# Attention in a six-layer kernel: loop begun on half a stack, second batch prepared inside it, ten identity products ahead of the first scores

### Which function is being tuned?

```python
x = x + attn(_layernorm(x))
# attn, for 2 batches of 1024 rows, 16 heads of 8:
kqv = x @ W_kqv.T
k, q, v = jnp.split(kqv, 3, axis=2)            # then to heads
q = q * cos + _rotate_half(q) * sin
k = k * cos + _rotate_half(k) * sin
q = w_q * q / (norm(q) * 8 ** -0.5 + 1e-6)
k = w_k * k / (norm(k) * 8 ** -0.5 + 1e-6)
att = softmax(causal(q @ k.T / sqrt(8)))
y = (att @ v) @ W_proj.T
```

### What was edited?

The loop no longer waits for all eight pieces. It waits for the four pieces of batch 0 and all v, then runs ten 128 x 128 identity products, then the first scores. The first group of heads is loaded in two halves: the first half of the rows as soon as pieces 0 and 1 are in DRAM, and the other half after pieces 2 and 3; steps 0 and 1 of the loop (four fills) use the first half alone. In batch 0's preparation VectorE no longer rotates tiles of batch 1 in between, and ScalarE copies batch 1's k and q out of PSUM unrotated. Batch 1's rotation runs on VectorE after batch 0's last piece; its squares move from ScalarE to GpSimd; its root is computed on VectorE by a guess and three Newton steps; and its normalisation, turning over and splitting are done on TensorE and VectorE between units 0 to 4 of the loop. Batch 1's stacks are waited for by group of heads. (`LATE`, `TURN_AFTER` and the calls below; the branch for unbounded scores is changed too, and its flag decides whether it runs.)

```diff
+        LATE = (2, 4)
+        TURN_AFTER = [ENDS[u] + n for u in LATE for n in (0, 2)]
...
SyncE
+                        if n == 2:
+                            sp.wait_ge(*at("scr_half", i, 16 * 2 * len(SAME)))
+                            sp.wait_ge(sem("lanes"), 16 * 2 * B)
+                            load_stack(0, 0, slice(0, HALF))
+                    sp.wait_ge(*at("scr", i, 16 * len(SAME) * (4 * b + 2)))
                     for hg in range(NHG):
...
+                        load_stack(b, hg, slice(HALF if (b, hg) == (0, 0) else T * b, T * (b + 1)))
GpSimd
+                def squared(t):
+                    rotated(t)
...
+                    nc.gpsimd.tensor_tensor(sq[1][:, t % 2, :], kq(t), kq(t), ALU.mult).then_inc(sem("sq", i), 1)
...
+                for t in range(TB):
+                    rotated(t)
+                for t in range(TB, TB + 6):
+                    squared(t)
+                t = TB + 6
+                for s_ in range(len(STEPS)):
                     if masked(s_):
+                        causal(s_)
+                        if t < NT:
+                            squared(t)
+                            t += 1
VectorE
+                def newton_step():
+                    link(nc.vector.tensor_tensor(power, rough, rough, ALU.mult))
+                    link(nc.vector.scalar_tensor_tensor(out=power, in0=power, scalar=0.5 / AD, in1=ss[1], op0=ALU.mult, op1=ALU.mult))
+                    link(nc.vector.scalar_tensor_tensor(out=rough, in0=power, scalar=-1.5, in1=rough, op0=ALU.add, op1=ALU.mult))
...
+                def late_parts(n):
+                    parts, ts, k = parts_of(n)
+                    dve.wait_ge(*at("kqT", i, n + 1))
+                    nc.vector.tensor_scalar(parts[:, 0, ts], turned(n), attw[:, AW_NWT + k:AW_NWT + k + 1], None, ALU.mult
+                                            ).then_inc(sem("part1", i), 1)
+                    rest_of(n)
+                    dve.wait_ge(*at("rest", i, n + 1))
+                    nc.vector.tensor_copy(parts[:, 1, ts], rest[1][:, n % 2, :]).then_inc(sem("part2", i), 1)
+                    third_part(n)
...
+                for t in range(TB, TB + 6):
+                    rope(t)
+                    if t > TB + 1:
+                        square_sums(t - 2)
...
+                def between(u):
+                    if u == 0:
+                        square_sums(NT - 2)
+                        square_sums(NT - 1)
+                        dve.wait_ge(*at("ss", i, NT))
+                        newton_guess()
+                    elif u == 1:
+                        for _ in range(3):
+                            newton_step()
+                        newton_root()
+                        normalise(1)
+                    elif u in LATE:
+                        late_parts(4 + 2 * LATE.index(u))
+                        late_parts(5 + 2 * LATE.index(u))
ScalarE
+                def unrotated(t):
+                    act.wait_ge(*at("kqvp", i, t + 1))
+                    nc.scalar.activation(kq(t), ps[:, 4 + t % 4, 0:2 * D], ACT.Copy)
+                    values(t)
...
-                act.wait_ge(*at("split", i, 2 * NC))
+                act.wait_ge(*at("split", i, 4))
TensorE
-                pe.wait_ge(*at("split", i, 2 * NC))
+                pe.wait_ge(*at("split", i, 4))
+                pe.wait_ge(*at("Va", i, NT))
                 pe.wait_ge(sem("warm"), 4)
+                keep_busy(7, 10)
...
+                            if n == 0 and FILL * k + x == 0:
+                                pe.wait_ge(sem(stacked(0, 0), i), 16 * 2)
+                            elif n == 0 and FILL * k + x == FIRST_BANK[s_] and (s_ == 2 or STEPS[s_ - 1][0:2] != (b, hg)):
+                                assert s_ == 2 or STEPS[s_][0:2] != (0, 0)
                                 stack_landed(b, hg)
...
+                    if 0 in kts and u - 2 in LATE:
+                        pe.wait_ge(*at("rest", i, 6 + 2 * LATE.index(u - 2)))
...
+                    if s_ in TURN_AFTER:
+                        kq_transposes(4 + TURN_AFTER.index(s_))
```

More of the change, by code:

```diff
@@ L193, in build @@
         nulltok = sb("nulltok", [P, D])
-        ARENA = 33 * 1024 + 512
+        ARENA = 33 * 1024 + 544
         arena_at = nc.sbuf_base
@@ L261, in build @@
         head = [("Qs", AH // 2 * B * T // 2), ("Ks", AH // 2 * B * T // 2), ("V", NT * (AH + 1) * VW)]
-        v = carve(head + [("kq", NT * 2 * D), ("rot", 2 * 2 * D), ("sq", 2 * 2 * D), ("rest", 2 * HALF),
-                          ("parts0", 3 * T), ("parts1", 3 * T), ("ss", NT * 32), ("rr", NT * 32)])
+        late = [("rot1", 2 * 2 * D), ("sq1", 2 * 2 * D), ("rest1", 2 * HALF), ("parts1", 3 * T), ("ss1", TB * 32)]
+        loop = [("P", 3 * HG * HALF), ("yq", 2 * HALF), ("yn", QC * HALF), ("rc", 2 * 16)]
+        size = lambda views: sum(words for _, words in views)
+        v = carve(head + [("kq", TB * 2 * D), ("rot0", 2 * 2 * D), ("sq0", 2 * 2 * D), ("rest0", 2 * HALF),
+                          ("parts0", 3 * T), ("ss0", TB * 32), ("rr0", TB * 32)])
+        assert carve.at["rr0"] + TB * 32 <= size(head + loop)
+        general = [("tmp", 2 * P), ("mx", 3 * TB * AH), ("msp", 3 * T // 2), ("mrest", T)]
+        v |= carve(head + loop + general)
+        v |= carve(head + loop + late)
         Qs = v["Qs"].bitcast(BF16).rearrange("p (h t) -> p h t", h=AH // 2)
@@ L267, in build @@
         Va = v["V"].rearrange("p (t c) -> p t c", t=NT)
-        kq = v["kq"].rearrange("p (t c) -> p t c", t=NT)
-        rot = v["rot"].rearrange("p (i c) -> p i c", i=2)
-        sq = v["sq"].rearrange("p (i c) -> p i c", i=2)
+        KQ = [x.rearrange("p (t c) -> p t c", t=TB) for x in (v["kq"], XT[:, :])]
+        kq = lambda t: KQ[t // TB][:, t % TB, :]
+        rot = [v[f"rot{b}"].rearrange("p (i c) -> p i c", i=2) for b in range(B)]
+        sq = [v[f"sq{b}"].rearrange("p (i c) -> p i c", i=2) for b in range(B)]
         split = [v[f"parts{b}"].bitcast(BF16).rearrange("p (k c t) -> p k c t", k=2, c=3) for b in range(B)]
[L273 to L277, removed]
+        rest = [v[f"rest{b}"].rearrange("p (i c) -> p i c", i=2) for b in range(B)]
+        ss = [v[f"ss{b}"].rearrange("p (t h) -> p t h", t=TB) for b in range(B)]
+        root_of, rough, power = (v["rest1"][:, TB * 32 * n:TB * 32 * (n + 1)].rearrange("p (t h) -> p t h", t=TB) for n in range(3))
+        rr = [v["rr0"].rearrange("p (t h) -> p t h", t=TB), root_of]
         Pa = v["P"].rearrange("p (i q) -> p i q", q=HALF)
@@ L280, in build @@
         yn = v["yn"].rearrange("p (i q) -> p i q", i=QC)
-        YT = v["YT"]
+        YT = XT
         tmp = v["tmp"].rearrange("p (i q) -> p i q", i=2)
@@ L349, in build @@
         ORDER = ((0, (0,)), (0, (1, 3)), (1, (0,)), (1, (1,)), (0, (2,)), (1, (6,)), (1, (4,)), (1, (2,)), (1, (5, 7)), (1, (3,)))
+        assert ORDER[0][0] == ORDER[1][0] == 0
         assert sorted((qc, kt) for qc, kts in ORDER for kt in kts) == [(qc, kt) for qc in range(QC) for kt in range(4 * qc + 4)]
@@ L376, in build @@
         AP_BANK = [6 + u % 2 for u in ADD_AT]
+        LATE = (2, 4)
+        TURN_AFTER = [ENDS[u] + n for u in LATE for n in (0, 2)]
         assert ENDS[ADD_AT[0]] < ENDS[ADD_AT[0] + 1] and UNIT[-1] == UNITS
[L379 removed]
+        stacked = lambda b, hg: f"stack_{hg}"
         block = ctx.enter_context(nc.Block())
@@ L407, in attn, with load_stack @@
             def attn(i):
+                def load_stack(b, hg, ts):
+                    pair = slice(HG // 2 * hg, HG // 2 * (hg + 1))
+                    for k, dst in enumerate((Qs, Ks)):
+                        src = scr[k].rearrange("(h r d) m t -> (r d m) h t", r=2, d=AD)
+                        sp.dma_start(dst[:, pair, ts], src[:, pair, ts]).then_inc(sem(stacked(b, hg), i), 16)
                 if i:
                     sp.wait_ge(*x_of(i, NC - 1))
+                sp.wait_ge(sem("once"), 3)
+                unbounded = sp.value_load(flag[0:1, 0:1], min_val=0, max_val=1)
                 for b in range(B):
@@ L424, in attn @@
                             sp.wait_ge(sem("branched", i), 1)
[L425 to L434, removed]
+                        load_stack(b, hg, slice(HALF if (b, hg) == (0, 0) else T * b, T * (b + 1)))
+                    with sp.If(unbounded > 0):
                         sp.wait_ge(*at("mx", i, 2 * b + 2))
@@ L574, in attn, with rotated @@
                     pool.wait_ge(*x_of(i, NC - 1))
-                for t in range(NT):
+                def rotated(t):
                     pool.wait_ge(*at("roped", i, t + 1))
-                    nc.gpsimd.tensor_tensor(kq[:, t, :], kq[:, t, :], rot[:, t % 2, :], ALU.add).then_inc(sem("kq", i), 1)
-                for s_, (b, hg, qc, kts, last_) in enumerate(STEPS):
-                    if masked(s_):
[L582 to L591, removed]
+                    nc.gpsimd.tensor_tensor(kq(t), kq(t), rot[t // TB][:, t % 2, :], ALU.add).then_inc(sem("kq", i), 1)
@@ new lines, in squared, with causal @@
```

(163 more changed lines are left out.)

8 lines of the change are left out of this document (2 added, 6 removed).

### What did one profiled run look like?

The page is one execution under the profiler, slowest core; times in us unless marked ns, Lnnn a source line. Parts: engine busy times, 40 slices in busy tenths (PEclk is TensorE's granted clock), DMA queues, the critical chain, the costliest instruction groups (busy, mean ns, idle before and its releaser), DMA issues.

```text
span 789.7 us, 13275 instructions
## 1 busy us (share of the span) xinstructions
PE 625.1 (79%) x4658; PEld 464.6 (59%) x4658; DVE 450.9 (57%) x1411; ACT 428.8 (54%) x815; POOL 318.1 (40%) x416
## 2 busy tenths in 40 slices
PE   6789786479999994288795799999459668999990
PEld 3666683222222222176595699999447667999980
DVE  7865759831132117876758255556458763555572
ACT  5565424589999997156426344344234553434450
POOL 1152443213232322071524557756340055776553
PEclk9799999579999998599997599999869869999996
DMA  8220000678000000020002766668300047667654
GB/s 329 105 110 1 1 2 0 214 239 295 4 2 1 2 1 1 0 110 1 1 8 55 267 195 195 209 209 217 109 23 1 2 129 277 199 201 223 173 161 167
DMA packets 36470, 87.61 MB, mean 111 GB/s; under 512 B 5168, under 2 KB 20144, under 8 KB 35376
## 3 DMA queue, kind: packets, MB, share of 16 engines
q1 hardware_dynamic: 31280, 76.13, 29.0%
q0 software_dynamic: 5120, 10.58, 4.9%
HBM read 69.75 MB, written 16.94 MB: 110 GB/s over the span
## 4 chain that ended last, share of the span: by engine, by line
PE 35%; DVE 6%; ACT 4%; DMA 3%; issue 1%; POOL 1%; SPq 0%; DVEq 0%
PE ps L2003 19%; PE ps L2014 9%; PE ps L1803 1%; DMA arena<-xs,wqk 1%; PE ps L1990 1%; DMA arena<-yd 1%; PE ps L2039 1%; ACT Xn L1291 1%; ACT wqk L1514 1%; DVE X L1041 1%; DVE stats L665 1%; ACT arena L1506 1%; DMA yd<-arena,wqk 1%; PE ps L1953 0%; PE ps L2059 0%
## 5 line engine op out<-in xcount | busy, mean ns | idle before, releaser
L2003 PE MATMUL ps<-arena 128*128 128x256 f32 (+1 forms) x768 | 156.6, 356 | 2.6 <-issue 1.3
L1536 ACT ACTIVATE arena<-ps,arena 128x256 f32<-128x256 f32 (+1 forms) x192 | 84.1, 439 | 129.1 <-issue 77.1
L2003 PEld LDWEIGHTS ps<-arena 128*128 128x128 f32 x768 | 130.4, 198 | 18.5 <-issue 3.4
L1483 ACT ACTIVATE arena<-ps 128x1024 f32<-128x1024 f32 x144 | 132.4, 1330 | 2.1 <-PE ps L1893 1.8
L1007 DVE SCALAR_TENSOR_TENSOR arena<-ps,arena 128x256 f32<-128x256 f32 (+1 forms) x192 | 84.2, 439 | 83.5 <-ACT arena L1536 81.7
L638 POOL DMA_INDIRECT yd<-arena,wqk x80 | 78.7, 984 | 69.5 <-DVE arena L1029 58.5
L602 POOL DMA_INDIRECT arena<-xs,wqk x80 | 77.7, 971 | 31.2 <-issue 15.2
L589 POOL TENSOR_SCALAR_AFFINE_SELECT arena<-arena 128x512 f32<-128x512 f32 x64 | 40.1, 639 | 105.9 <-ACT arena L1483 105.9
L2014 PE MATMUL ps<-arena 128*128 128x128 f32 x640 | 79.5, 275 | 2.0 <-DVE arena L1029 2.0
L1916 PE MATMUL ps<-arena 128*32 128x512 f32 (+3 forms) x768 | 79.2, 500 | 1.0
L2014 PEld LDWEIGHTS ps<-arena 128*128 128x128 f32 x640 | 75.2, 192 | 2.5 <-issue 2.4
(11 more groups left out here) (296 smaller groups left out, 1148.0 us busy)
## 6 DMA issues: line engine op xcount, KB each, us to landing
arena<-in_wall SPq DMA_DIRECT2D x48, 836.0 KB, 4.6
arena<-slots SPq DMA_DIRECT2D x2, 2048.0 KB, 7.8
arena<-scr_q SPq DMA_DIRECT2D x8, 512.0 KB, 6.5
arena<-scr_k SPq DMA_DIRECT2D x8, 512.0 KB, 7.7
arena<-yd SPq DMA_DIRECT2D x8, 512.0 KB, 5.5
xs<-Xn SPq DMA_DIRECT2D x8, 260.0 KB, 4.8
scr_q<-arena SPq DMA_DIRECT2D x4, 384.0 KB, 4.6
scr_k<-arena SPq DMA_DIRECT2D x4, 384.0 KB, 4.3
```

Source lines behind the costliest of these rows:

```text
L1483: nc.scalar.activation(Pa[:, n0:n0 + FILL, :], ps[:, bank:bank + FILL, :], ACT.Exp, scale=AD ** -0.5).then_inc(sem("exp", i), 1)
L1536: nc.scalar.activation(sl[:, k % 3, 0:rows], ps[:, k % 3, 0:rows], ACT.Silu, bias=raw[:, slot, EW_BA + f:EW_BA + f + 1]).then_inc(sem("sil ...
L2003: ins = mm(ps[:, bank, 0:rows], raw[:, slot, w + P * f:w + P * (f + 1)], xTt[:, j % 2, 0:rows], start=True, stop=True)
```

### How fast was the old version?

| | |
|---|---|
| time, median of 3 | 796.52 us (791.01 to 796.75) |
| the profiled execution's own time | 791.56 us |
| its span | 789.7 us |
| PE busy | 625.1 us (79%) |
| DVE busy | 450.9 us (57%) |
| ACT busy | 428.8 us (54%) |
| POOL busy | 318.1 us (40%) |
| exponentials of the loop (ACT L1483) | 144, mean 1330 ns as recorded, busy 132.4 us |

### What did the forecast say?

The prediction took the loop to be bound by ScalarE's exponentials: about 9 us gained by the earlier start, gap of 3 us included, less 1 to 2 us given back, net about 8 us: 788 us, range 781 to 795.

### Did it help?

New time over old: 1.0105, so slower.

The change makes the kernel slower by 1%: 801.98 us, median of 10 runs (799.69 to 804.52), against 794.56 us (788.34 to 801.26) for the kernel before, a ratio of 1.0105, 95% interval 1.0069 to 1.0141. The profiled execution took 801.79 us with a span of 799.9 us. The two traced executions are 10.2 us apart and the medians 7.4 us, since the one traced before (791.56 us) was 3 us under its median.

The account below looks back on a forecast made before the run.

Parts of the forecast that it names:

- the sum of what is given back in the loop: In the loop of exponentials: 1 to 2 us lost to batch 1's normalisation; turning piece 4 mostly hides behind queued scores.
- The start: Ahead of the loop: start set by DMA, first exponential near 152.5 us instead of 164.67.
- The gap until the second half of the first group's stack landed: Early in the loop: four fills used up by 156 us, fifth exponential near 159, a gap of 3 us.
- ScalarE alone sets the loop's pace: In the loop: exponentials fill 29.86 of 30 us on ScalarE, against TensorE 28.40 and VectorE 7.75.
- The hold of the normalisation: In the loop: batch 1's Newton steps and normalisation, 9 us on VectorE, delay the next unit's transpose and TensorE: 1 to 2 us.
- The strongest rival: In the loop: some 20 us of added VectorE work reaches the exponentials in full, about 807 us; slower by over 1%: 0.09.

### Why was the prediction wrong?

The forecast was 788 us, a gain of 8 us in the loop of exponentials that ScalarE fills; the kernel took 801.98 us against 794.56 us, 1% slower.

**The main cause** is two branches that are never taken, one on VectorE and one on TensorE, which skip the code for unbounded scores. Before, each engine had one such branch for both batches and passed it while it waited anyway (VectorE was idle for 11.93 us, TensorE for 4.21). The change cut each in two, by batch, and put VectorE's for batch 0 ahead of the rotation of the last two tiles and TensorE's for batch 1 between the two batches' scores, where the loop depends on them. VectorE stood 6.70 us at its branch and TensorE 4.45 us, and with what followed from them ScalarE lost 8.07 and 6.19 us. With these two branches left out and all else kept, the kernel took 789.83 us, 0.5% less than the 793.46 us of the kernel before beside it; its loop took 140.8 us instead of 154.9.

**The step that failed** is the sum of what is given back in the loop: it put 1 to 2 us there, for VectorE's normalisation of batch 1 alone. It counted instructions and no branches; a skipped branch has no row in the profile before, and what it may have cost there lay inside a wait that was needed. In the outcome the two branches took another 14.3 us (8.07 + 6.19). With the normalisation's 4.53 us that is 18.8 us given back, against 9.6 us gained by the earlier start (12.3 less the gap of 2.73).

**Why a skipped branch is expensive here.** With the same two branches over one or a few instructions, no stand was left and the time was 790.06 us, so testing and jumping are cheap and the length of the skipped code is what costs. With the long branches and the loads of the later groups of heads held back until the branch was past, the stands were 2.73 and 1.86 us and the time 794.47 us, so these loads more than double a stand. This fits a fetch of the code behind the jump, which waits among the loads when these fill the transfer engines, but the fetch is argued and not shown. Two packets of the instruction queues arrive in VectorE's stand of 6.70 us and two in its stand of 2.73 us; in TensorE's stand of 1.86 us there is none, and one arrives just ahead of it. The Trainium skill, "Runtime: NRT & Kernel Launch", section "Instruction fetch mechanics", says that a taken branch whose target lies outside the fetched window forces a DMA fetch before execution goes on; the stands are as one would expect from that, with 6.70 us under load, 2.73 us with nearly idle transfer engines and none for a short jump. The Trainium skill, "Advanced Engine Details and Errata", section "Control Flow Timing", gives about 108 ns for a compare-and-branch; the short branches are in line with that, as no idle time shows at them.

**Why VectorE's branch reached the loop at all.** GpSimd's queue had the rotation and squares of tile 14, which need VectorE past its branch, ahead of the loop's second mask (the zeroing above the diagonal), for which TensorE's product with v waits. With the squares of the last two tiles put behind the third and fourth masks instead of the first and second, VectorE still stood 6.53 us, but the gap in the exponentials was gone and the kernel took 795.5 us.

**What held.** The start: the first exponential was forecast 12.2 us earlier and came 12.3 us earlier, measured from the first turning of the layer's rows. The gap until the second half of the first group's stack landed was forecast at 3 us and was 2.73 us. That ScalarE alone sets the loop's pace where nothing stands was right: 25.00 of 25 us busy beside batch 1's work.

**What was mis-sized.** The hold of the normalisation was forecast at 1 to 2 us and took 4.53 us: VectorE did unit 1's division, ten small operations and the normalisation in one go, TensorE waited 3.55 us for them, and 1.3 us of small gaps followed while its clock was granted at 0.69 and 0.89 (196 to 200 and 200 to 204 us). That alone brings the forecast gain of 8 us down to some 5, near the 0.5% (about 4 us) that the kernel without branches showed.

**The strongest rival** that the prediction named, all 20 us of VectorE's added work reaching the exponentials, gave 807 us, near the measured time, but for the wrong reason: that work is still there in the kernel without the two branches, which took 789.83 us.

**The ten identity products** that TensorE makes ahead of the first scores were given no price. They ended at 149.40 us, TensorE then stood 3.72 us until the first half of the stack had landed, and the clock, 1.00 while they ran, was granted at 0.52 from 153 to 157 us, where the loop begins. So by the trace they neither held the loop nor kept the clock up; a kernel without them was not run.

### What carries over to other kernels?

A branch that is never taken is not free in a tight stretch: count it as a stand of its engine, some 2 to 7 us here, when it jumped over hundreds of instructions, and look at what the transfer engines do at that moment. Place it where its engine waits anyway, or keep the skipped code short. And when an in-order queue gets extra work between items that the critical loop needs, ask what that work waits for, not how long it takes.

### What did the runs show of the hardware that was not expected?

A stand at a skipped branch is told as "issue" and depends on the traffic: 6.70 and 4.45 us while loads of stacks took 93% and 64% of the transfer engines' time in it, 2.73 and 1.86 us with those loads held back. The only trace of its cause is packets of the instruction queues. Two of them arrive in each of the two VectorE stands of 6.70 and 2.73 us, and none in the 6.5 us behind VectorE's branch (160.5 to 167 us) in the kernel where it skips one instruction. But they are no sure sign: none lies in TensorE's stand of 1.86 us, and in the kernel with the short branches three arrive from 227 to 231 us, where TensorE works on.

TensorE's clock was granted at 0.50 from 157 to 172 us, a stretch in which it made nothing from 163 to 169 us, and came back to 1.00 once the loop ran (176 to 185 us). After its own stand it was at 0.50 from 240 to 244 us. At 0.50, eight products with v and four of scores took 1.93 and 1.04 us, at 1.00 1.06 and 0.61 us, while two exponentials take 1.94 us. So the large gaps have small ones of 0.40 to 0.90 us behind them; behind the two branches and the normalisation these come to 3.2 us (0.57 + 0.90 + 0.40 + 0.90 + 0.41) of the 21.5.
